# A 12-sublayer transformer stack: delta masks, recurrent weights, norms, y and GELU rescheduled in the first six units

**Profile.** How to read it: one execution, slowest core, us unless ns; L and a number is a source line. 1 busy time by engine, 2 the same in 40 slices (tenths; PEclk the granted TensorE clock), 3 DMA queues, 4 the chain that set the end, 5 groups by cost and what they waited for, 6 DMA issues and landing times.

```text
span 1258.3 us, 22021 instructions
## 1 busy us (share of the span) xinstructions
PE 1113.8 (89%) x6785; PEld 944.9 (75%) x6785; DVE 836.6 (66%) x2279; ACT 610.7 (49%) x1427; POOL 547.2 (43%) x662
## 2 busy tenths in 40 slices
PE   4868667679979999999899999998899998999997
PEld 3757556567767777986676777887699997899995
DVE  4775637477897876566876877556856665666666
ACT  3324536242111434556775866654555554555552
POOL 4566556265144547026333443622344442444430
PEclk9889779789998999999999999999999999999999
DMA  6311411213001303443101234453101010010101
GB/s 205 113 45 51 168 51 52 92 59 104 19 1 44 138 1 107 125 122 79 39 20 39 45 120 168 127 151 106 38 26 45 30 44 32 26 46 30 44 6 34
DMA packets 48180, 87.81 MB, mean 70 GB/s; under 512 B 9504, under 2 KB 28320, under 8 KB 47520
## 3 DMA queue, kind: packets, MB, share of 16 engines
q1 hardware_dynamic: 41392, 71.93, 18.2%
q0 software_dynamic: 3968, 8.85, 2.4%
q10 hardware_dynamic: 2736, 5.97, 1.3%
HBM read 61.23 MB, written 19.20 MB: 64 GB/s over the span
## 4 chain that ended last, share of the span: by engine, by line
PE 59%; DVE 22%; ACT 9%; issue 6%; POOL 2%; DMA 1%; SPq 0%; DVEq 0%; POOLq 0%; ACTq 0%
PE ps L289 18%; PE ps L290 16%; PE ps L291 16%; DVE a_ptl L1922 4%; PE ps L1898 3%; DVE a_p L1857 2%; ACT a_pth L1914 2%; ACT a_p L1865 1%; DVE x L1611 1%; DVE ffn_hf L776 1%; PE ps L945 1%; PE ps L459 1%; PE ps L425 1%; DVE stats L335 1%; DVE x L1126 1%
## 5 line engine op out<-in xcount | busy, mean ns | idle before, releaser
L1883 POOL TENSOR_SCALAR a_p<-a_p,small 128x128 f32<-128x128 f32 (+3 forms) x256 | 132.0, 532 | 221.0 <-DVE small L1874 221.0
L1865 ACT ACTIVATE a_p<-a_p,small 128x128 f32<-128x128 f32 (+3 forms) x256 | 141.6, 554 | 76.7 <-DVE small L1857 76.1
L1922 DVE TENSOR_TENSOR a_ptl<-ps,a_pth 128x384 fp32r<-128x384 f32 (+1 forms) x192 | 106.7, 596 | 65.0 <-ACT a_pth L1914 64.8
L289 PE MATMUL ps<-xh,wh 128*128 128x512 f32 x304 | 129.4, 426 | 19.9 <-POOL wl L524 12.7
L290 PE MATMUL ps<-xl,wh 128*128 128x512 f32 x304 | 125.0, 411 | 0.0
L291 PE MATMUL ps<-xh,wl 128*128 128x512 f32 x304 | 124.2, 408 | 0.0
L1914 ACT ACTIVATE a_pth<-ps 128x384 fp32r<-128x384 f32 (+1 forms) x192 | 90.4, 524 | 62.5 <-PE ps L1898 62.3
L1857 DVE CUSTOM_DVE_ANT_0 a_p<-ps,maskrow 128x128 f32<-128x128 f32 (+3 forms) x256 | 111.8, 484 | 4.1 <-PE ps L291 2.1
L401 POOL TENSOR_TENSOR rstd<-veps,nhalf 128x4 f32<-128x4 f32 x24 | 26.3, 1095 | 167.6 <-DVE veps L345 167.6
L1898 PE MATMUL ps<-ident,a_p 128*128 128x128 f32 x640 | 86.5, 283 | 4.5 <-DVE a_kl L1922 2.1
L491 POOL TENSOR_SCALAR wh<-raw 128x256 fp32r<-128x256 f32 (+1 forms) x64 | 44.4, 694 | 105.7 <-PE ps L291 105.6
(11 more groups left out here) (367 smaller groups left out, 3380.9 us busy)
## 6 DMA issues: line engine op xcount, KB each, us to landing
raw<-in_w SPq DMA_DIRECT2D x32, 384.0 KB, 3.1
raw<-in_qk SPq DMA_DIRECT2D x16, 512.0 KB, 3.4
raw<-moe_x SPq DMA_DIRECT2D x60, 128.0 KB, 2.2
moe_y<-m_y SPq DMA_DIRECT2D x60, 128.0 KB, 1.7
m_raw<-in_ex SPq DMA_DIRECT2D x8, 608.0 KB, 8.1
m_a<-in_ex SPq DMA_DIRECT2D x8, 608.0 KB, 5.1
raw<-in_v SPq DMA_DIRECT2D x16, 256.0 KB, 2.6
moe_x<-drh SPq DMA_DIRECT2D x8, 480.0 KB, 4.9
```

The source lines that it names most:

```text
L289: pe.matmul(o, l[0], r[0], start=start, stop=False, skip_group_check=True)
L1865: s.activation(p[:, par, P_AT[i]:P_AT[i + 1]], p[:, par, P_AT[i]:P_AT[i + 1]], ACT.Exp, bias=h_nmx[:, par, i:i + 1], scale=scale, accum_ou ...
L1883: g.tensor_scalar(pp, pp, h_inv[:, par, i:i + 1], 1.0, ALU.mult, ALU.mult).then_inc(sem("at_norm"), 1)
L1922: ins = v.tensor_tensor(dst, ps[:, bank, 0:cols], f32(hi), ALU.subtract)
```

**Starting point.**

| | before |
|---|---|
| time, median of 3 runs | 1261.16 us (1260.61 to 1261.93) |
| profiled execution | 1260.42 us, span 1258.3 us |
| PE busy (matmul) | 1113.8 us, 89% of the span |
| DVE busy | 836.6 us, 66% |
| ACT busy | 610.7 us, 49% |
| POOL busy | 547.2 us, 43% |
| mean granted clock of PE | 0.954 |

**Computes.**

```python
x = L0_attn_x                                             # 2 batches x 512 tokens x 256
x = x + 0.5 * _L0_ffn_ref(_layernorm(x), w_gate, w_up, w_down)   # units 0, 1 (hidden 1024, silu)
x = x + _L0_attn_ref(_layernorm(x), ...)                          # units 2, 3: recurrent layer
x = x + 0.5 * _L0_ffn_ref(_layernorm(x), ...)                     # units 4, 5, same weights
x = x + 0.5 * _L1_ffn_ref(_layernorm(x), ...)                     # units 6, 7: routed, sparse deltas
...                                                               # eight more sublayers, unchanged

def _L0_attn_ref(x, ...):
    xy = jnp.einsum('bsh,rh->bsr', x, W_xy)
    xr, y = jnp.split(xy, 2, axis=-1)
    xc = _causal_conv1d(xr, conv_w, conv_b)
    x_gate_pre = _block_diag_linear(xc, ig_w, ig_b)
    a_gate_pre = _block_diag_linear(xc, ag_w, ag_b)
    h = _rg_lru_scan(xc, x_gate_pre, a_gate_pre, a_param)   # sigmoids, softplus(a_param), exp, sqrt, scan
    return jnp.einsum('bsr,hr->bsh', jax.nn.gelu(y, approximate=False) * h, W_resid)

def _L1_ffn_ref(x, gate_w, W, atoms, expert_atom_weights, importance, mask_idx):
    ...                                                     # top 2 of 8 experts, weights rw
    deltas = jax.nn.softmax(expert_atom_weights, axis=-1) @ atoms
    weighted = deltas * jax.nn.sigmoid(importance)          # 8 x 2048 values
    rows, cols = mask_idx // H, mask_idx % H                # 2048 positions in a 256 x 256 matrix,
    ...                                                     # values at equal positions are added

ternary: threshold = 0.7 * mean(|w|) per row, q = (w > thr) - (w < -thr)   # last layers' weight
```

**Modification.**

- The row indices are held as 16-bit integers instead of fp32 for the masks; all 16 masks and their sums stand in unit 0 (before: 13 and 11, the rest in unit 1).
- The recurrent layer's weights come in by the SP queue at the start; ACT rounds them ahead of and in chunk 0, and POOL takes the low parts behind chunks 1, 2 and 3 (before: behind chunks 4 to 7). The softmax and softplus exponentials stand ahead of the first `act_T`, and the softplus start ahead of the first `dve_T`.
- POOL: `pool_ln(4)` and `pool_ln(5)` stand ahead of `pre(4)` and `pre(5)`, the first two chunks' splits; the `wt` weights are loaded and split behind unit 5 instead of behind unit 1; the 16 scatters all stand in unit 1, two behind each chunk and four at its end (before: one behind each chunk, four at the end, six in unit 4).
- Recurrent units: norm, transpose and x product one chunk earlier; the y product behind `gate_up(3)` and GELU behind chunk 3 (before: behind `gate_up(6)`, and behind the roots); `pe_rg_wait` puts 27 matmuls on constant data into the wait before the output product.
- The ternary quantization moves from unit 5 to the ends of units 1 and 4.

```diff
-            _d_pad2=([P, 8 * T + RG_COLS], F32), d_row=([P, NS], F32), d_eq=([P, EQ_BUFS, NS], BF16))
+            _d_pad2=([P, 8 * T + RG_COLS], F32), d_row=([P, NS], U16), d_eq=([P, EQ_BUFS, NS], BF16))
...
@@ pe_ffn, units 1 and 4
-                if u == 1:
-                    pe_equal(pe, EQ_SUM_LATE)
-                down(0)
-                gate_up(2)
                 if u == 1:
                     pe.wait_ge(sem("d_cmb"), 3)
                 pe_T(pe, r)
+                down(0)
+                pe_rg_x(pe, r)
+                gate_up(2)
                 down(1)
-                pe_rg_x(pe, r)
                 gate_up(3)
+                pe_rg_y(pe, r)
                 down(2)
...
                 gate_up(6)
-                pe_rg_y(pe, r)
                 down(5)
                 gate_up(7)
+                pe_rg_wait(pe, r)
                 pe_rg_out(pe, r)
...
@@ act_ffn, units 1 and 4
                 chunk(0)
+                act_norm(s, r)
                 chunk(1)
-                act_norm(s, r)
-                chunk(2)
                 act_T(s, r)
                 act_rg_x(s, r)
+                chunk(2)
+                act_rg_conv_hi(s, r, 0)
...
                 chunk(3)
-                act_rg_conv_hi(s, r, 0)
+                act_rg_gelu(s, r)
+                act_rg_conv_hi(s, r, 1)
                 chunk(4)
-                act_rg_conv_hi(s, r, 1)
                 act_rg_sigmoids(s, r, 0)
                 chunk(5)
                 act_rg_sigmoids(s, r, 1)
                 act_rg_decay(s, r)
                 act_rg_roots(s, r)
-                act_rg_gelu(s, r)
                 act_rg_gated_hi(s, r)
...
@@ dve_ffn
                 dve_residual(v, u, 0.5, ready)
+                dve_ternary(v, u)
                 dve_T(v, nxt)
...
+        def pe_rg_wait(pe, r):
+
+            b = r - 2
+            pe.wait_ge(sem("rg_sigm"), 4 * (b + 1))
+            for name, n in (("rg_th", 4), ("rg_sqrt", 8), ("rg_scan", 8), ("rg_g", 6)):
+                pe.wait_ge(sem(name), DC * (b + 1))
+                pe_warm(pe, n, 0)
...
-        EQ_MASK = {1: [0], 2: [1], 3: [2, 3], 4: [4, 5], 5: [6, 7, 8], 6: [9, 10], 7: [11, 12]}
-        EQ_SUM = {4: [0, 1, 2, 3], 5: [4, 5], 6: [6, 7, 8], 7: [9, 10]}
-        EQ_MASK_LATE = [13, 14], [15]
-        EQ_SUM_LATE = [11, 12, 13, 14, 15]
+        EQ_MASK = {1: [0, 1], 2: [2], 3: [3], 4: [4, 5, 6, 7], 5: [8, 9, 10, 11], 6: [12, 13, 14, 15]}
+        EQ_SUM = {4: [0, 1, 2, 3], 5: [4, 5, 6, 7], 6: [8, 9, 10, 11], 7: [12, 13, 14, 15]}
...
@@ act_delta, unit 0
-                s.dma_start(rg_wf[:, :], a["rglru"]).then_inc(sem("rg_w_in"), 16)
-            if u == 0 and 4 <= j <= 7:
-                act_rg_weights(s, j - 4)
...
-        def act_softplus(s):
-
+        def act_exps(s):
+
+            s.wait_ge(sem("d_max"), 1)
+            s.activation(d_sm, d_ew, ACT.Exp, bias=d_max, accum_out=d_sum).then_inc(sem("d_exp"), 1)
+            s.activation(d_sg, d_imp[:, :], ACT.Exp, scale=-1.0).then_inc(sem("d_exp"), 1)
             s.wait_ge(sem("sp_abs"), 1)
             s.activation(sp_y, sp_abs, ACT.Exp, scale=-1.0).then_inc(sem("sp_y"), 1)
...
         def dve_start(v):
             dve_ln(v, 0)
+            dve_delta_max(v)
+            dve_softplus_start(v)
             dve_T(v, 0)
...
@@ sync
-            sp_resident(sp, "wt")
             sp_zero_x(sp)
             sp.dma_start(d_q3[:, :, :], a["weight3"]).then_inc(sem("d_in_q3"), 16)
             chunks(4)
             chunks(5)
+            sp_resident(sp, "wt")
...
@@ gpsimd
             pre(0)
+            pool_rg_weights(g, 0)
+            pool_rg_weights(g, 1)
             for i in range(1, CH0 // 2):
                 for p in range(2):
                     pool_chunks(g, 0, i, p)
-                    if i >= 2:
-                        pool_rg_weights(g, 2 * i + p - 4)
+                    if i == 1:
+                        pool_rg_weights(g, 2 + p)
...
                     pool_chunks(g, 1, i, p)
-                    pool_scatter(g, [2 * i + p - 2])
-            pool_resident(g, "wt")
-            pool_scatter(g, range(6, 10))
+                    k = 4 * i + 2 * p - 4
+                    pool_scatter(g, [k, k + 1])
+            pool_scatter(g, range(12, NK))
+            pool_ln(g, 4)
             pre(4)
-            pool_ln(g, 4)
             pool_ln(g, 3)
...
                     pool_chunks(g, 4, i, p)
-                    pool_scatter(g, [8 + 2 * i + p])
+            pool_ln(g, 5)
             pre(5)
-            pool_ln(g, 5)
             pool_ln(g, 6)
...
                     pool_chunks(g, 5, i, p)
+            pool_resident(g, "wt")
             pool_resident(g, "lin1", 3)
...
@@ scalar
             act_start(s)
+            act_exps(s)
             act_T(s, 0)
+            act_rg_weights(s, 0)
+            act_rg_weights(s, 1)
```

More of the change, by code:

```diff
@@ L32 @@
 U32 = mybir.dt.uint32
+U16 = mybir.dt.uint16
 P = 128
@@ L67 @@
 RES_AT = {"wt": E * 2 * D, "lin1": 0, "sh2": 0, "att2": 0}
-ORDER = [("u", 0), ("u", 1), ("r", "wt"), ("u", 4), ("u", 5), ("r", "lin1"), ("r", "sh2"), ("r", "att2"),
+ORDER = [("u", 0), ("u", 1), ("u", 4), ("u", 5), ("r", "wt"), ("r", "lin1"), ("r", "sh2"), ("r", "att2"),
          ("u", 20), ("u", 21)]
@@ L706, in pe_ffn @@
             else:
-                pe_delta(pe, u, 1)
                 down(0)
@@ L736, in act_ffn @@
                 chunk(0)
+                act_norm(s, r)
                 chunk(1)
-                act_norm(s, r)
-                chunk(2)
                 act_T(s, r)
                 act_rg_x(s, r)
+                chunk(2)
+                act_rg_conv_hi(s, r, 0)
+                if u == 4:
+                    act_table(s)
                 chunk(3)
-                act_rg_conv_hi(s, r, 0)
+                act_rg_gelu(s, r)
+                act_rg_conv_hi(s, r, 1)
                 chunk(4)
-                act_rg_conv_hi(s, r, 1)
                 act_rg_sigmoids(s, r, 0)
@@ L760, in act_ffn @@
                 for j in range(CH0):
-                    if j == CH0 - 2:
+                    if j == 5:
                         act_norm(s, u + 1)
@@ L794, in dve_ffn @@
                     dve_stats(v, r)
[L795 to L798, removed]
                     dve_combined(v)
[L800 to L803, removed]
+                chunk(0)
+                chunk(1)
                 dve_rg_pad(v, r)
@@ L806, in dve_ffn @@
                 dve_rg_conv(v, r, 0)
-                chunk(3)
+                chunk(2)
                 dve_rg_conv_lo(v, r, 0)
                 dve_rg_conv(v, r, 1)
+                chunk(3)
+                dve_rg_conv_lo(v, r, 1)
                 chunk(4)
-                dve_rg_conv_lo(v, r, 1)
+                dve_rg_gate_input(v, r, 0)
                 chunk(5)
-                dve_rg_gate_input(v, r, 0)
                 dve_rg_gate_input(v, r, 1)
@@ L1409, in pe_rg_gates @@
                 if c == 0:
-                    pe.wait_ge(sem("rg_tap"), DC * b + k + 1)
+                    pe.wait_ge(sem("rg_gelu"), DC * b + k + 1)
                 else:
@@ L1561, in pe_moe1 @@
             pe.wait_ge(sem("delta_lo"), 4)
-            pe.wait_ge(sem("w_split"), RAW0["wt"] + 2)
             def pair(k):
@@ L1582, in pe_moe1 @@
             units_done(pe, u)
+            pe.wait_ge(sem("w_split"), RAW0["wt"] + 2)
             for t in range(TT):
@@ L1779, in dve_lin1 @@
             dve_ln(v, u + 1)
-            v.wait_ge(sem("lin_in"), 48)
+            v.wait_ge(*since("lin_in", 48))
             for t in range(TT):
@@ L2042, in dve_att2 @@
                 dve_fill(v, f0 + f, f % 3, dst[:, f // 2, :], hi[:, f // 2, :], bias=att_cols[:, col:col + 1])
-            v.wait_ge(sem("a2_bv_in"), 16)
+            v.wait_ge(*since("a2_bv_in", 16))
             for t in range(TT):
@@ L2374, in build, with sp_delta_first @@
         d_sg, d_wt, d_r1, d_r2, d_cmb = [d_work[:, k, :] for k in range(5)]
-        QUARTERS = ((5, 1), (5, 2), (5, 3), (5, 4))
-        EQ_MASK = {1: [0], 2: [1], 3: [2, 3], 4: [4, 5], 5: [6, 7, 8], 6: [9, 10], 7: [11, 12]}
-        EQ_SUM = {4: [0, 1, 2, 3], 5: [4, 5], 6: [6, 7, 8], 7: [9, 10]}
-        EQ_MASK_LATE = [13, 14], [15]
-        EQ_SUM_LATE = [11, 12, 13, 14, 15]
+        QUARTERS = ((5, 0), (5, 1), (5, 3), (5, 4))
+        EQ_MASK = {1: [0, 1], 2: [2], 3: [3], 4: [4, 5, 6, 7], 5: [8, 9, 10, 11], 6: [12, 13, 14, 15]}
+        EQ_SUM = {4: [0, 1, 2, 3], 5: [4, 5, 6, 7], 6: [8, 9, 10, 11], 7: [12, 13, 14, 15]}
+        def sp_delta_first(sp):
+            sp.dma_start(d_ew, a["expert_atoms"]).then_inc(sem("d_in0"), 16)
+            sp.dma_start(d_imp[:, :], a["importance"]).then_inc(sem("d_in0"), 16)
         def sp_delta(sp):
-            sp.dma_start(d_ew, a["expert_atoms"]).then_inc(sem("d_in"), 16)
-            sp.dma_start(d_imp[:, :], a["importance"]).then_inc(sem("d_in"), 16)
             sp.dma_start(d_col[:, 0, :], a["idx_col"]).then_inc(sem("d_in"), 16)
```

(61 more changed lines are left out.)

11 lines of the change are left out of this document (2 added, 9 removed).

**Effect.** Run time went down by 1.3%.

| | before | after |
|---|---|---|
| time, median of 4 runs | 1261.55 us (1260.61 to 1262.56) | 1243.62 us (1241.15 to 1251.2) |
| ratio after / before | | 0.9869, 95% interval 0.9834 to 0.9905 |
| profiled execution | 1260.42 us, span 1258.3 us | 1251.2 us, span 1249.0 us |
| mean granted clock of PE | 0.954 | 0.967 |

The change is 18 us faster. The profiled execution of after was the slowest of its four. A difference of 3 us or less from it is inside its own spread.

The account below looks back on a forecast made before the run. In the first 300 us PE was taken to be held by its helpers, not its own work. Terms 13 + 5 + 7 + 3 + 1 - 4.5 = 24.5 us gave 1237 us, range 1222 to 1255.

Parts of the forecast that it names:

- Recurrent weights: Unit 0: rounding them ahead of the third chunk removes POOL's waits for ACT and PE's for splits; 13 us with the clock.
- Masks from 16-bit indices and out of unit 1: DVE: 16-bit rows halve a mask's 1.58 us, and unit 1's start loses 3.8 us of waits; 5 us gained.
- Norms first on POOL: Starts of units 4 and 5: of 13.5 us that PE's transposes wait for norms, about 7 us goes.
- Recurrent order and fillers: Before the output product: shorter chain without GELU offsets cover lost with y, fillers keep the clock up; 3 us gained.
- Ternary steps out of unit 5: Unit 5: the ternary work leaves it; 1 us gained.
- The late start: Start: softplus waits for all constants, the last landing at 17.2 us, so PE starts about 4.5 us later.
- The missing term: scatters in pairs: Unit 1, strongest way to the other side: paired scatters hold POOL 25 us more; with `wt`'s delay, time ends at 1266 us.
- wt behind unit 5: Unit 7's norm, in the same opposing case: `wt` delays it by 5 us; with the paired scatters this eats the sum.

**Why the prediction was right.**

The change made the kernel 18 us faster, 1261.6 to 1243.6 us; 1237 us (24.5 us faster) was forecast, and the measured time lies inside the range of 1222 to 1255. The main cause is the one put first: POOL (GpSimd) no longer waits in unit 0 for ACT to round the recurrent weights. (A unit is one batch of one sublayer; the change touches units 0 to 6.) With those weights alone put back behind chunks 4 to 7 the kernel took 1260.2 us, and unit 0 71.1 us instead of 56 to 59. The sum stood for the wrong set of sizes all the same. The gains, forecast at 29 us, came to 34.4 when each was undone alone, and the costs, forecast at 4.5, to 17.9, of which 15.6 had been left out of the sum. That the two errors are of opposite sign, so that the forecast missed by only 6.6 us, is partly luck.

- **Recurrent weights, forecast 13 us.** Undoing them alone cost 16.6 us. Before, POOL stood up to 6.33 us for ACT, and PE waited 10.5 us for the splits in unit 0; in the changed kernel it waited for none there, and with the weights late again 8.7 us. The granted clock of PE over unit 0 was 0.91 in the changed kernel and 0.86 with the weights late. The mechanism was right and the size close.
- **Masks from 16-bit indices and out of unit 1, forecast 5 us.** A mask of 128x2048 took 750 ns (median) instead of 1386, about halved as forecast (the 1.58 us of the forecast came from two masks merged in one row). With 32-bit rows alone back, the masks staying in unit 0, the kernel took 1252.3 us, 8.7 more. The forecast had the right direction and too small a term: with four masks a chunk PE waits for them, 3.9 us in all, and the sum had not asked what the new crowding would cost without the faster form. What the move out of unit 1 is worth by itself was not tried.
- **Norms first on POOL, forecast 7 us.** With both norms behind the splits again the kernel took 1252.9 us, 9.3 more, and the transposes waited 4.98 and 5.23 us. The forecast kept half of the 13.5 us of these waits for the scatters; in the changed kernel they are down to 0.5 us, but PE waits 9.2 us instead of 2.8 for the activations' low parts at the same two places, behind the ternary steps.
- **Recurrent order and fillers, forecast 3 us.** This step failed: no gain was found. Without the filler matmuls (26 in each of the two waits) the time was 1244.0 us, although the granted clock over the 20 us around the output product fell from 1.00 to 0.82. With the whole old order put back, tried on a version with single scatters, the time went from 1228.0 to 1229.0 us, a difference inside the noise. The chain through DVE sets when the output product can begin, 53.7 us into unit 4 without fillers and 53.6 with them.
- **Ternary steps out of unit 5, forecast 1 us.** Put back, they gave 1243.1 us, the same. Unit 5 grew by 6.7 us and units 4 and 1 shrank by 5 and 1.2 to 2.6. A shorter unit 5 in the profile was no gain: the work was ahead of the splits of units 4 and 5 instead.
- **The late start, forecast at 4.5 us lost.** Here two errors cancelled. The first matmul came 8.4 to 9.4 us later, not 4.5: the landing time of the last constant was read from the trace of before (10.5 us from issue) and not raised for the traffic of the changed kernel, which has 1 MB of recurrent weights in flight beside it (13.9 and 14.6 us in two executions). But the delay is worth much less at the end. With the softplus waiting for its own parameters alone the first matmul was back at 14.7 us and the kernel took 1241.3 us, 2.3 less, which the spread doesn't tell from nothing. Unit 0 took 5.5 us longer than in the quicker execution of the changed kernel: ACT waited for the weights' load (4.02 us) and then for DVE (5.33 us), and the 32 small matmuls of the deltas took 7.0 us at a granted clock of 0.50, against 4.0 us at 0.92.
- **The missing term: scatters in pairs.** The forecast named them only as the way in which the change could fail, at 25 us, and let them "keep the rest" of the norms' waits in the sum. They cost 15.6 us. Each second scatter of a pair waits 2.0 to 4.2 us for the first to land, as each waits for the one before it, and POOL, which stands in that wait, splits no weights; PE waited 4.28 and 3.93 us behind two of them. The 25 us were not far off as time of POOL: its waits between scatters in unit 1 rose from 10 to 24 us, and six more scatters at about 1 us each make 20 us (an estimate from the two timelines). What failed was to leave this out of the sum. With one scatter behind each chunk in units 1 and 4 the kernel took 1228.0 us, unit 1 66.8 us instead of 83 to 85, and the granted clock from the x product to the end of unit 1 was 0.97 instead of 0.87. The Trainium skill (DMA: Bandwidth & Descriptors, "Anatomy of one DMA — SWDGE (gpsimd) path") says that a small transfer's fixed cost is dominated by completion latency, about 2 us. The trace agrees in order of size: from one scatter's start to the next it took 2.35 us where nothing else ran, and 3.3 to 5.2 us within the chunks. In the kernel before, the pairs alone cost 7.4 us: unit 1 grew by 11.3 us, of which 7.3 are a longer wait for the norm behind the scatters. Why they cost more in the changed kernel stays open.
- **wt behind unit 5.** The norm of unit 7 stands behind that split, and unit 6 grew from 28.1 to 31.3 us, the 3 us of which the forecast had spoken as 5. With the norm ahead of it, among other mends, unit 6 took 27.2 us. It wasn't tried alone.

Undone one at a time the parts come to 16.6 + 8.7 + 9.3 + 0.4 - 0.6 for the weights, masks, norms, fillers and ternary steps, less 15.6 for the scatters and 2.3 for the start, which is 16.5 us, where 18 were measured. Parts of such a chain needn't add up, and each has an uncertainty of some 3 to 5 us, so that this is a check of sizes and no more. One thing stays open: why the same kernel takes 1241 to 1244 us in some executions and 1249 to 1251 in others. The small matmuls of the deltas ran 4.0 us in a quick one and 6.5 in a slow one, behind a wait for DVE of 0.8 and 4.4 us, which explains some 3 us; the stretch behind unit 6, which no version changes, differed by up to 7 us between profiled executions. What makes DVE late in some of them wasn't found.

A version with single scatters, the parameters first, the norm of unit 7 ahead of the `wt` split and the ternary steps behind the splits took 1215.6 us, ratio 0.9647 (0.9591 to 0.9702) to before.

**What to carry to other kernels.**

An engine that splits weights for the matrix engine must not stand in a wait: put anything that waits (for another engine's rounding, for a transfer to land) where a whole chunk's time lies between the issue and the wait, here one transfer per chunk and not two. When a change moves several things between stages, price the new place as well as the old: a stage that gets shorter has often only lent its work to another, and a late start is worth only what the next limit leaves of it. A transfer's landing time read from a trace holds only for the traffic of that trace.

**What the runs showed of the hardware.**

- A comparison of 128x2048 elements into bf16 took 1386 ns from fp32 and 750 ns from uint16 (medians), with an fp32 scalar per partition in both.
- A scatter of 128 rows of 32 bytes took about 1 us of POOL to issue; scatters that wait for each other followed at 2.35 us in quiet stretches and at 3.3 to 5.2 us with splits and loads around them.
- Matmuls on constant data in the waits held the granted clock at 1.00 instead of 0.82 over 20 us, and the time didn't change.
- A 128 KB load on ACT's queue landed 10.5 us after its issue in one kernel and 13.9 and 14.6 us in two executions of the other, with 1 MB more issued ahead of it on the SP queue.
- 32 small matmuls took 3.7 to 4.0 us where PE had waited 0.7 to 0.8 us ahead of them, and 4.8 to 7.0 us where it had waited 1.8 to 4.5 us; at 4.0 us the granted clock was 0.92, at 7.0 us 0.50.
